# A transformer stack in two streams: the second stream's start moved from 8 to 40 steps behind the first

**Profiler page.** One profiled execution on the slowest core, in us unless ns is written; L12 is line 12 of the kernel. 1 busy time (PEld: TensorE's weight loads), 2 busy tenths in 40 slices (PEclk: granted clock), 3 DMA queues, 4 the chain that ended last, 5 costly groups with the idle time before them and its releaser, 6 DMA issues.

```text
span 563.8 us, 10354 instructions; the slowest of 8 cores (556.4 to 563.8 us)
## 1 busy us (share of the span) xinstructions
PE 457.8 (81%) x4160; PEld 283.3 (50%) x4160; DVE 352.9 (63%) x886; ACT 225.6 (40%) x379; POOL 146.4 (26%) x196
## 2 busy tenths in 40 slices
PE   4479977589986999579895899568998797899777
PEld 2325655325563566246661355325676363567535
DVE  4646757546657645689755556488765539875553
ACT  3424541124355221145452335155563336565331
POOL 5430010300010000100012000169872206997230
PEclk9678995589987999789995999698999699999969
DMA  5780001000010000000010000000000000000000
GB/s 108 189 249 2 1 11 25 4 0 1 14 26 1 1 0 2 0 1 2 1 25 15 0 2 1 0 1 2 1 3 1 2 0 1 2 1 2 2 1 37
DMA packets 9843, 10.43 MB, mean 18 GB/s; under 512 B 3858, under 2 KB 7108, under 8 KB 9796
## 3 DMA queue, kind: packets, MB, share of 16 engines
q1 hardware_dynamic: 9796, 9.77, 6.9%
HBM read 7.67 MB, written 0.52 MB: 15 GB/s over the span
## 4 chain that ended last, share of the span: by engine, by line
PE 60%; DVE 20%; ACT 11%; issue 4%; POOL 3%; DMA 1%; SPq 0%; DVEq 0%; POOLq 0%
PE bank_s L550 10%; PE bank_o L574 4%; ACT probs_t L626 3%; PE bank_j L1303 3%; PE bank_j L326 3%; PE bank_s L560 2%; PE bank_o L928 2%; PE bank_s L1232 2%; DVE row_max L661 2%; DVE probs L663 2%; PE bank_s L1474 2%; PE bank_j L586 2%; PE bank_s L909 2%; PE bank_s L915 2%; PE bank_o L1245 2%
## 5 line engine op out<-in xcount | busy, mean ns | idle before, releaser
L370 POOL TENSOR_TENSOR root<-var,minus_half 128x4 f32<-128x4 f32 x18 | 18.5, 1032 | 274.1 <-DVE var L343 274.1
L550 PE MATMUL bank_s<-keys,q_half 128*64 128x512 f32 x256 | 74.2, 685 | 3.1 <-ACT probs_t L626 1.0
L626 ACT ACTIVATE probs_t<-bank_s 128x512 f32<-128x512 f32 x64 | 34.7, 594 | 65.1 <-PE bank_s L560 65.1
L661 DVE TENSOR_REDUCE row_max<-bank_s 128x16 f32<-128x1024 f32 x24 | 29.4, 1224 | 32.0 <-PE bank_s L550 31.9
L574 PEld LDWEIGHTS bank_o<-values,probs_t 128*64 128x64 f32 x1024 | 35.1, 139 | 21.8 <-issue 14.9
L1369 POOL TENSOR_TENSOR keys<-keys 128x1024 f32<-128x1024 f32 x16 | 37.8, 2362 | 31.1 <-DVE keys L1411 31.1
L326 PE MATMUL bank_j<-ident,x_norm 128*128 128x128 f32 x72 | 23.4, 422 | 26.2 <-DVE x_norm L361 16.7
L635 ACT ACTIVATE probs<-probs 128x1024 f32<-128x1024 f32 x32 | 34.0, 1062 | 19.1 <-DVE probs L663 19.1
L560 PE MATMUL bank_s<-ident,probs 128*128 128x128 f32 x256 | 33.9, 275 | 6.3 <-ACT probs L635 6.3
L574 PE MATMUL bank_o<-values,probs_t 128*64 128x18 f32 x1024 | 34.8, 211 | 5.0 <-ACT probs_t L626 5.0
L560 PEld LDWEIGHTS bank_s<-ident,probs 128*128 128x128 f32 x256 | 28.4, 141 | 10.2 <-ACT probs L635 10.0
(11 more groups left out here) (286 smaller groups left out, 986.4 us busy)
## 6 DMA issues: line engine op xcount, KB each, us to landing
w<-in_moe SPq DMA_DIRECT2D x3, 512.0 KB, 7.1
w_qkv<-in_wqkv SPq DMA_DIRECT2D x2, 768.0 KB, 7.5
keys<-k_t SPq DMA_DIRECT2D x64, 16.0 KB
w_up<-in_up SPq DMA_DIRECT2D x2, 341.0 KB, 7.9
x<-in_x_in SPq DMA_DIRECT2D x2, 256.0 KB, 5.6
ctx<-in_ctx_t SPq DMA_DIRECT2D x2, 256.0 KB, 5.5
w_lo<-in_lo SPq DMA_DIRECT2D x2, 256.0 KB, 7.8
keys<-ctx SPq DMA_DIRECT2D x32, 16.0 KB
```

What stands on the lines that cost most here:

```text
L550: last = pe.matmul(st.bank_s[b * S:(b + 1) * S, c, :], st.q_half[c][:, tok], st.keys[:, :, tok], start=not masked, stop=True, skip_group_c ...
L626: act.activation(st.probs_t[:, c * PAIRS // 2:(c + 1) * PAIRS // 2, :], turned_4[:, c, :, :], ACT.Copy).then_inc(pt_ready.sem, 1)
L661: dve.tensor_reduce(st.row_max[:, :], source, AX, ALU.max).then_inc(max_ready.sem, 1)
```

**Old kernel.**

| | before |
|---|---|
| time, median of 3 | 565.13 us |
| profiled execution: time, span of its slowest core | 565.47 us, 563.8 us |
| PE busy, 4160 matmul records | 457.8 us (81%) |
| DVE busy | 352.9 us (63%) |
| ACT busy | 225.6 us (40%) |
| POOL busy | 146.4 us (26%) |
| chain that ended last: PE, DVE, ACT, issue | 60%, 20%, 11%, 4% |
| mean granted clock of the 8 cores | 0.891 to 0.902 |

**Task.**

```python
x = x + L0_xattn(layernorm(x), ctx)     # 16 heads of 8, softmax over 64 keys
x = x + L0_ffn(layernorm(x))            # low-rank experts, routed by cosine
x = x + L1_xattn(layernorm(x), ctx)     # the same with a causal mask and biases
x = x + L1_ffn(layernorm(x))            # 16 experts, top 4, silu(g) * u
x = x + L2_xattn(layernorm(x), ctx)     # no projections, relu on the output
x = x + L2_ffn(layernorm(x))            # r * (relu(k)**2 @ W_v), r a sigmoid
x = x + L3_xattn(layernorm(x), ctx)
x = x + L3_ffn(layernorm(x))            # 2 layers: local attention, 8 heads of 64; gated gelu MLP
```

**Change tried.** One constant. Both streams' stages, steps and instructions stay as they are; the order in which an engine meets the second stream's instructions among the first's is another. Both lags are 8 more than a multiple of a round of 16, so where both streams are in the same kind of attention, their rounds stand half a round apart as before.

```diff
 ROUND = 16
 AFTER = ROUND // 2 + 1
-LAG = ROUND // 2
+LAG = 5 * ROUND // 2
```

**Forecast.** TensorE was taken to bound the kernel with both streams in attention, short chains between attentions. 565 - 6 + 8 + 8 + 8 = 583, said as 580 us as the terms overlap in part; range 564 to 598.

**Effect.** The edit cost 17.7% of the run time.

With the second stream 40 steps behind, the kernel takes 664.49 us (median of 4 runs, 664.43 to 666.6) against 565.38 us: 1.177 times as long, 95% interval 1.173 to 1.180. It is 99 us slower.

A forecast was written before the change was run, and what follows sets the result against it.

The forecast's parts named there:

- Direction: Whole kernel: slower by over 0.5% at a chance of 0.72, faster by over 0.5% at 0.20, within 0.5% at 0.08.
- the rate of the mixed steps: Attention of one stream beside other work of the other: 0.50 to 0.56 us a step, no better than now.
- the sum of 7.5 us: One stream's attention round, scores to copy: 7.1 us before handovers, some 7.5 with them, or 0.47 a step.
- Clock: Stretches between attentions: a higher clock gives back perhaps 2 us at each of three crossings, -6 us.
- Local attention: Layer norm and MLP steps beside local attention are drawn out: about +4 us for each layer, +8.
- Ends: Start and end of the kernel: 32 more steps at 0.50 are 16 us, half of it returned: +8.
- Tables: Gelu alternating with exp of local attention: some 12 more table loads of 1.28 us, half in the chain: +8.

The follow-up runs named there:

- 1048: Lag set to 1048 in place of 8, so the second stream's first step comes after the first stream's last; 922.63 us in one run.
- the kernel with 48 of them: Kernel with a lag of 40, with Gelu in the MLP and Sigmoid in the channel mix replaced by Silu; 683.52 us.

**Why the prediction was wrong.**

**Main cause.** With the second stream 40 steps behind, one stream's attention stands beside the other's norms and routing, and the two chains run in good part one after the other, because each engine takes its instructions in the fixed order of its queue. (In a step every program takes one piece of each stream; 16 steps are a round, one tile of cross attention; L0 to L3 are the four cross attentions.) Sorted by what the two streams are in, 254 steps of attention beside other work took 0.668 us each, where like beside like took 0.453 and 0.53 at a lag of 8 (+45 us), and 136 steps of local attention beside other work 0.787 where the mean of like beside like was 0.60 (+25 us); 17 us more fell in steps of attention beside attention, for a reason that stays open, and some 10 at the ends. In the slowest round of attention L1 a ready exp stood 3.2 us behind the other stream's copy, and a ready row maximum 2.9 us. That the norms' chains hold up the attention beside them was shown by cutting them short with the order kept, so that TensorE no longer waited for the normalisation: it took 33 us off at a lag of 40 and 12 at a lag of 8. For local attention the blocking is read from the trace alone; no run tested it.

**Direction: right, size: far off.** Slower by 15 us was forecast, in a range up to 598 us; it was 99 us and 664.5.

**The step that failed** was the rate of the mixed steps. The prediction had attention's loop at 7.5 us a round, or 0.47 us a step, and let the other stream's chain nearly disappear beside it, at 0.50 to 0.56. They took 0.668. It was wrong twice. First, the sum of 7.5 us was too short: with the streams run one after the other the first stream's rounds took 8.0 to 10.7 us, in L1 9.1 to 10.1 at a clock of 0.65. In one such round the scores took 3.1 us up to the row maximum (2.4 at full clock) where the sum had 1.94, and the turning and copying 2.3 where it had 1.7. Second, the neighbour's chain was not hidden: the first 44 steps of attention L1 took 24.4 us alone and 32.8 us beside routing and norm. The trace of before already had rounds of 8 to 10 us in L1 with both streams in attention. With the time of one stream alone beside it, 24.4 us for the same 44 steps that took 24.8 with two, this says that the second stream's attention was nearly free there, and little was to be won by putting it elsewhere.

**Clock, forecast to give back 6 us:** the other way. The same 4160 matmul records took 457.8 us of TensorE before and 495.4 after, and the stretch of 33 us in attention L1 had a granted clock of 0.68, where the same 44 steps had 0.90 before. In them TensorE was busy for 22.8 of 33 us, and before for 21.6 of 25. The clock is a part of the loss and not the bulk of it: TensorE's busy time grew by 38 us in all, so even if each of them had held up the kernel, over 60 of the 101 us between the two spans would be left. The Trainium skill, TensorE: Matmul & The Clock Gate, Part 1, says that "the default state is throttled, and activity releases the throttle"; the stretches here agree, 0.65 with one stream's attention alone and 0.90 with two in the same 44 steps.

**Local attention, forecast at +8 us for both layers:** right in direction, measured 25. (The 80 us for 103 steps, 0.78 a step, that were its start are those of a window wider than the stage; by steps it is 0.67 with both streams in it.) GpSimd's queue has its part in it. The timeline of the kernel after, in local attention of the second stream beside the first one's norm:

```profile
507.60 0.17 DVE L343 TENSOR_SCALAR var<-mean_var 128x4 f32<-128x4 f32 x1
...
510.65 1.90 POOL L1381 TENSOR_TENSOR keys<-keys,l_root 128x1024 f32<-128x1024 f32 x1
512.63 1.04 POOL L1387 TENSOR_TENSOR wide<-wide,l_sum 128x512 f32<-128x512 f32 x1
513.63 1.02 POOL L370 TENSOR_TENSOR root<-var,minus_half 128x4 f32<-128x4 f32 x1
...
515.89 1.90 PE L326 MATMUL bank_j<-ident,x_norm 128*128 128x128 f32 x4 [4.34 <-DVE x_norm L358]
...
521.86 1.04 PE L1256 MATMUL bank_s<-ident,keys 128*128 128x128 f32 x8
```

The input of the norm's root (L370) is ready at 507.8 us, but the root waits till 513.6 behind two steps of the other stream. TensorE's queue waits for the norm and then does the first matmuls of that stream's MLP, and so the other stream's turning L1256, whose input was ready at 512.6 (the end of L1381), starts at 521.9. Each held up the other.

**Ends, forecast at +8:** some 10. **Tables, forecast at +8 for 12 more loads:** 8 more, by an estimate 5 to 10 us: with Gelu and Sigmoid replaced by Silu 28 loads were added where the edit was to take them away, and they cost 19 us.

**What stays open:** how the 45 us divide between the lowered clock and the order. With the norm's second step (scaling, turning, copy) put 3 steps behind its first in place of 9, and nothing else changed, 12 to 14 us were gained up to attention L3 (at a lag of 8 some 10 were lost), but on the slowest core only 2 to 4 us in the end, and no run held the clock still. Open too is why attention beside attention became slower, 0.453 to 0.518 us a step.

**What to carry to other kernels.**

The two streams of this kernel, woven in a fixed order, hid each other's latency almost wholly with both in attention, half a round apart: 0.453 us a step for two where one alone takes 0.44. Beside a stage with long chains of short steps the in-order queues made the chains add up in good part, though no engine was full: 0.668 us a step, where one alone takes 0.44 and the other 0.36. Before moving a stream, compare one stream's loop alone with the loop of two: if they take about the same (24.4 and 24.8 us here), the overlap is there already. Take the loop's durations at the clock that the trace shows with half of the work, here 0.65 and not 1.

**What the runs showed of the hardware.**

- TensorE's busy time for the same 4160 matmul records was 457.8, 495.4 and 609.0 us at lags of 8, 40 and 1048, with mean granted clocks of 0.891, 0.851 and 0.705 on the slowest core: in these runs less overlap went with a slower TensorE.
- With the norm's step moved at a lag of 40, the cores of one execution differed by 11 us, by the clock they were granted (0.85 to 0.87 against 0.83) for the same program: core 0 had 0.86 to 1.0 in a stretch of attention L3 (345 to 406 us) where core 6 had 0.75 to 0.78. The slowest core sets the time, so a gain of some 13 us on six cores showed as 2 to 4 us.
- A table load took 1.283 us of ScalarE. In the kernel with 48 of them, 45 began within 0.02 us of the end of the instruction ahead, and 39 were followed by the next within 0.02 us: no drain is seen around them.
